# Folding the attention's keys and values into the edges' loop of a graph transformer layer

## What was changed

Constants, table and edges become one function, `graph`, in one block. The first stage makes only the table, the target scores and the stored transposed rows. Keys, values and `dots` move into the edges' loop: each pair of groups loads one stored tile again and takes it through three steps that lie one pair apart. The loop's first 108 groups carry the 50 tiles; `mix` is then computed before the last four groups. To make room, PSUM banks that were double (`pR`, `pkv`) or separate (`pA` and `pC`, `pR` and `pB`) become single or shared. The deviation of keys and values is taken by Ln and Exp instead of Sqrt. The copy of x with the output bias is dropped; the bias is added by a one-row matmul in the combining stage. The edges' preparation on VectorE now lies ahead of the nodes' loop.

```diff
-        constants(nc, ident, iota_row, iota_col, zeros, eps_col)
-        project_and_mix(...)
-        edges(...)
-        feed_forward(nc, xb_d, xnT_d, agg_d, mix, router, w1T, w3T, w2T, ident, eps_col, zeros, out)
+        graph(...)
+        feed_forward(nc, x, xnT_d, agg_d, mix, b_out, router, w1T, w3T, w2T, ident, eps_col, zeros, out)
...
-        pR, pA, pO, pC = [ps("R0"), ps("R1")], ps("A"), [ps("O0"), ps("O1")], ps("C")
-        pW = ps("W")
-        pB = ps("B")
+        pRB, pAC, pO, pW = ps("RB"), ps("AC"), [ps("O0"), ps("O1")], ps("W")
+        pK, pV, pD = ps("K"), ps("V"), ps("D")
+        pR, pB, pS = pRB[:, 0:ET * HT], pRB[:, ET * HT:ET * HT + 4 * H], pRB[0:1, ET * HT + 4 * H:ET * HT + 5 * H]
+        pA, pC = pAC[0:H, 0:2 * P], pAC[0:1, 2 * P:2 * P + DIM]
+        pT, pP = pO, [pK, pV]
...
+        def tile_of(i, b, d):
+            u, q = i + (b // 2 - d) // 2, (b // 2 - d) % 2
+            return u, q, not isinstance(i, int) or 0 <= 2 * u + q < NT
...
+            def load_again(u, q):                                              # SyncE, each even group
+                sp.wait_ge(low_ok, since(2 * u + q - 1))
+                hold(sp)
+                sp.dma_start(xT_again[:, q, :, :].rearrange("p k n -> p (k n)"), xnT_d[ds(2 * u + q, 1), :, :]...).then_inc(again_in[q], 16)
...
+            def low_again(u, q):                                               # VectorE
+                dve.tensor_tensor(xT_low[:, q, :, :], xT_again[:, q, :, :], xT_high[:, q, :, :].bitcast(F32), ALU.subtract).then_inc(low_ok, 1)
+            def variances(u, q):
+                dve.tensor_reduce(var[:, q, :], sq.rearrange("p (g d) -> p g d", d=MDIM), AX.X, ALU.add).then_inc(var_ok, 1)
+                dve.tensor_scalar(spread[:, q, :], var[:, q, :], 1.0 / MDIM, EPS, ALU.mult, ALU.add).then_inc(spread_ok, 1)
+                dve.tensor_tensor(scale[:, q, :], spread[:, q, 0:MHEADS], spread[:, q, MHEADS:GROUPS], ALU.mult).then_inc(scale_ok, 1)
+            def scale_keys(u, q):
+                dve.tensor_tensor(kn[:, q, :]..., pK[:, :]..., rr[:, q, :]..., ALU.mult).then_inc(kn_ok, 1)
...
+                if front and kv_there:                                         # VectorE's step, after the one-hot
+                    if b % 2:
+                        low_again(kv_u, kv_q)
+                    else:
+                        scale_keys(kv_u, kv_q)
                 if back:
...
+                    if front:
+                        dve.wait_ge(cd_up, g + 1)
                     dve.tensor_tensor(cs[:, cp, 0:DIM]..., pC..., fac[:, cp, :]..., ALU.mult).then_inc(cs_ok[cp], 1)
+                if front and b % 2 and var_there:
+                    variances(var_u, var_q)
...
+            def inverse_roots(u, q):                                           # ScalarE
+                act.activation(log_scale[:, q, :], scale[:, q, :], ACT.Ln).then_inc(log_ok, 1)
+                act.activation(rr[:, q, :], log_scale[:, q, :], ACT.Exp, scale=-0.5).then_inc(rr_ok, 1)
             def step(i, b, front, back, sums):
+                if front and b % 2 == 0:
+                    u, q, there = tile_of(i, b, 3)
+                    if there:
+                        inverse_roots(u, q)
                 if back:
                     weights(*before(i, b))
...
+                if front:
+                    u, q, there = tile_of(i, b, 2) if b % 2 else tile_of(i, b, 1)
+                    if there:
+                        (squares_and_values if b % 2 else high_again)(u, q)
...
             def step(i, b, front, back, carried):                              # TensorE
                 if front:
                     turn_ends(i, b)
                     scores(*after(i, b))
+                    pe.wait_ge(rscan_ok, g + 1)
+                    pe.wait_ge(lscan_ok, g + 1)
                 if carried:
                     carry(*before(*before(i, b)))
                 if front:
                     turn_back(i, b)
                 if back:
                     sums(*before(i, b))
                     add_carried(*before(i, b))
+                if front:
+                    t, q, there = tile_of(i, b, 3) if b % 2 else tile_of(i, b, 2)
+                    if there:
+                        (dots if b % 2 else keys_and_values)(t, q)
...
-                    last = pe.matmul(pm[b][:, 0:DIM], xT[:, t % B, k * P:(k + 1) * P], mix[:, k, :], start=(k == 0), stop=(k == KC - 1))
-                last.then_inc(mixed, 1)
+                    pe.matmul(pm[b][:, 0:DIM], xT[:, t % B, k * P:(k + 1) * P], mix[:, k, :], start=(k == 0), stop=False)
+                pe.matmul(pm[b][:, 0:DIM], ones[0:1, :], bias[:, :], start=False, stop=True).then_inc(mixed, 1)
```

More of the change, by code:

```diff
@@ L526, in edges, with at_home @@
-        indices_in, chain_in, small_in = sem("indices_in"), sem("chain_in"), sem("small_in")
+        pT, pP = pO, [pK, pV]
+        in_G = G[:, :, :, :].rearrange("p b t n -> p (b t n)")
+        homes = iter(range(0, NBUF * ET * ROW + 1, 2 * DIM))
+        def at_home(width):
+            first = next(homes)
+            for _ in range(-(-width // (2 * DIM)) - 1):
+                next(homes)
+            return in_G[:, first:first + width]
+        xt = at_home(XB * DIM).rearrange("p (b n) -> p b n", b=XB)
@@ new lines, in graph @@
+        xn, xT = (at_home(2 * DIM).rearrange("p (b n) -> p b n", b=2) for _ in range(2))
+        xT = xT.rearrange("p b (k n) -> p b k n", k=KC)
+        proj = at_home(2 * WID).rearrange("p (b n) -> p b n", b=2)
+        wn_T = at_home(KC * DIM).rearrange("p (k n) -> p k n", k=KC)
+        lr = at_home(KC * 2 * HT).rearrange("p (k n) -> p k n", k=KC)
+        wcat = at_home(KC * WID).rearrange("p (k n) -> p k n", k=KC)
+        wcat_high, wcat_low = sb("wcat_high", [P, KC, WID], F32R), sb("wcat_low", [P, KC, WID], F32R)
@@ new lines, in since, with groups, run @@
+        def since(count):
+            return max(count, 0) if isinstance(count, int) else count
+        def tile_of(i, b, d):
+            u, q = i + (b // 2 - d) // 2, (b // 2 - d) % 2
+            return u, q, not isinstance(i, int) or 0 <= 2 * u + q < NT
+        def groups(eng):
+            def run(body):
+                body(0)
+                body(1)
+                with eng.Fori(2, 25) as i:
+                    body(i)
+                body(25)
+                body(26)
+            return run
@@ L576, in load @@
                 sp.dma_start(erw[0:WINDOW, c, :], er_table[ds(w, WINDOW), :]).then_inc(feats_in[c], 16)
+            for b in range(2):
+                sp.wait_ge(proj_stored[b], 32 * TURNS)
+                sp.wait_ge(xT_stored[b], 16 * TURNS)
             load(0, 0, 0)
@@ L611, in _ @@
                     load_penalties(g + 2, c, u + 1)
+            groups(sp)(four_groups)
+            four_groups(NG // 4 - 1)
             for c in range(2):
@@ L651, in _, with moments, normalise, low_nodes @@
         def _(dve):
-            dve.wait_ge(indices_in, 64)
+            def moments(t):
+                b = t % 2
+                dve.wait_ge(x_in[t % XB], 16 * (t // XB) + 16)
+                dve.bn_stats(stats[:, b, :], xt[:, t % XB, :]).then_inc(stats_ok, 1)
+                dve.wait_ge(stats_ok, t + 1)
+                hold(dve)
+                dve.bn_aggr(mv[:, b, :], stats[:, b, :]).then_inc(mv_ok, 1)
+            def normalise(t):
+                b = t % 2
+                dve.wait_ge(sd_ok, t + 1)
+                dve.reciprocal(rs[:, b:b + 1], sd[:, b:b + 1]).then_inc(rs_ok, 1)
+                dve.wait_ge(rs_ok, t + 1)
+                dve.wait_ge(turned, since(t - 1))
+                dve.tensor_scalar(xn[:, b, :], xt[:, t % XB, :], mv[:, b, 0:1], rs[:, b:b + 1],
+                                  ALU.subtract, ALU.mult).then_inc(xn_ok, 1)
+            def low_nodes(t):
+                b = t % 2
+                dve.wait_ge(xT_high_ok, t + 1)
+                dve.wait_ge(projected, since(t - 1))
+                dve.tensor_tensor(xT_low[:, b, :, :].rearrange("p k n -> p (k n)"), pT[b][:, 0:KC * P],
+                                  xT_high[:, b, :, :].rearrange("p k n -> p (k n)").bitcast(F32), ALU.subtract).then_inc(xT_low_ok, 1)
+            for t in range(2):
+                moments(t)
+                normalise(t)
+            dve.wait_ge(indices_in, 48)
             n = 0
@@ L681, in _ @@
                 then(dve.tensor_scalar(a[:, :, :], a[:, :, :], -1.0, BIG, ALU.add, ALU.mult))
+            dve.wait_ge(scores_folded, 1)
+            for k in range(KC):
+                dve.tensor_copy(wcat[:, k, DIM:WID], pP[0][:, k * 2 * HT:(k + 1) * 2 * HT]).then_inc(wcat_ready, 1)
+            dve.wait_ge(high_weights, 1)
+            dve.tensor_tensor(wcat_low[:, :, :], wcat, wcat_high[:, :, :].bitcast(F32), ALU.subtract).then_inc(low_weights, 1)
+            low_nodes(0)
+            for t in range(NT):
+                if t + 2 < NT:
+                    moments(t + 2)
+                if t + 1 < NT:
+                    low_nodes(t + 1)
```

(120 more changed lines are left out.)

610 lines of the change are left out of this document (218 added, 392 removed).

## The computation

```
xn = layernorm(x)
# graph attention
feat = (xn @ W_n).reshape(N, 8, 32)
e = (einsum(el[src], mask) + einsum(er[dst], mask) + einsum(em, mask)) / 3     # el, er: feat times attn_l, attn_r
e = where(e > 0, e, 0.2 * e)
a = exp(e - segment_max(e, dst)[dst]);  a = a / segment_sum(a, dst)[dst]
rst = segment_sum(feat[src] * a[:, :, None], dst)
# linear attention
q, k, v = split(xn @ w_qkv.T);  k, v = instance_norm(k), instance_norm(v)      # 8 heads of 64
dots = einsum('bhnd,bhne->bhde', k, v)
mix = (einsum(q, dots) / N) @ w_out.T + b_out
x = x + rst + mix
x = x + experts(layernorm(x))
```

## The kernel as it stood

| what | value |
|---|---|
| median of 3 runs | 2328.94 us (2326.3 to 2329.53) |
| profiled execution | 2322.45 us, its span 2320.9 us |
| busy share of the span: PE, PEld, DVE, ACT, POOL | 86%, 72%, 72%, 46%, 52% |
| granted TensorE clock, mean | 0.888 of full speed |
| DMA | 420.91 MB, 181 GB/s over the span |

### Its profile

The page is one execution under the profiler, slowest core; times in us unless marked ns, Lnnn a source line. Parts: engine busy times, 40 slices in busy tenths (PEclk is TensorE's granted clock), DMA queues, the critical chain, the costliest instruction groups (busy, mean ns, idle before and its releaser), DMA issues. The chain is left out here.

```text
span 2320.9 us, 45883 instructions
## 1 busy us (share of the span) xinstructions
PE 2004.6 (86%) x12054; PEld 1679.2 (72%) x12054; DVE 1674.3 (72%) x4225; ACT 1068.7 (46%) x2281; POOL 1208.6 (52%) x1299
## 2 busy tenths in 40 slices
PE   4999938988888888989888867529999999999997
PEld 4888826666666666666666655429999999999996
DVE  4888857777777778777777688716666766667665
ACT  2555513333333333333333255416666666666664
POOL 2555546777777777777777407722222222222222
PEclk8999958788989888787888887559999999999998
DMA  6333356666666666666677468667777777777775
GB/s 217 110 111 109 99 159 183 191 197 191 194 193 196 194 192 197 189 193 191 198 194 195 136 188 251 215 162 194 186 186 184 193 191 189 185 191 196 189 185 141
DMA packets 251693, 420.91 MB, mean 181 GB/s; under 512 B 48934, under 2 KB 171884, under 8 KB 251524
## 3 DMA queue, kind: packets, MB, share of 16 engines
q1 hardware_dynamic: 184868, 257.78, 34.9%
q0 software_dynamic: 66784, 162.69, 29.9%
HBM read 342.42 MB, written 79.57 MB: 182 GB/s over the span
## 5 line engine op out<-in xcount | busy, mean ns | idle before, releaser
L633 POOL DMA_INDIRECT edge_G<-node_table,edge_idx x784 | 750.3, 957 | 244.3 <-issue 235.7
L1644 POOL DMA_INDIRECT out_x<-ffn_y,ffn_tags x108 | 200.4, 1856 | 583.1 <-ACT ffn_y L1754 556.1
L908 PE MATMUL edge_O<-edge_G,edge_oh 128*128 128x264 f32 x1568 | 472.7, 464 | 0.0
L908 PEld LDWEIGHTS edge_O<-edge_G,edge_oh 128*128 128x128 f32 x1568 | 354.0, 233 | 75.1 <-issue 0.5
L833 ACT ACTIVATE edge_W<-edge_q 128x56 f32<-128x56 f32 x112 | 24.8, 221 | 615.1 <-DVE edge_q L738 615.1
L872 PE MATMUL edge_R<-edge_erw,edge_oht 128*128 128x32 f32 x1582 | 218.5, 294 | 94.6 <-ACT edge_oht L806 94.3
L872 PEld LDWEIGHTS edge_R<-edge_erw,edge_oht 128*128 128x128 f32 x1582 | 210.2, 213 | 118.3 <-issue 71.2
L1657 DVE TENSOR_TENSOR ffn_w_low<-ffn_w_whole,ffn_w_high 128x1368 fp32r<-128x1368 f32 x165 | 265.7, 1637 | 26.0 <-ACT ffn_w_high L1740 26.0
L1740 ACT ACTIVATE ffn_w_high<-ffn_w_whole 128x1368 fp32r<-128x1368 f32 x165 | 228.6, 1385 | 7.8 <-DMA ffn_w_whole<-in_w2T 6.0
L753 DVE TENSOR_TENSOR edge_G<-edge_G,edge_W 128x1792 f32<-128x1792 f32 x112 | 225.6, 2014 | 0.2 <-ACT edge_W L833 0.2
L1689 DVE TENSOR_TENSOR ffn_h_low<-ffn_h,ffn_h_high 114x512 fp32r<-114x512 f32 x162 | 112.2, 692 | 113.3 <-ACT ffn_h_high L1772 113.3
(11 more groups left out here) (297 smaller groups left out, 5545.0 us busy)
## 6 DMA issues: line engine op xcount, KB each, us to landing
edge_dstb<-in_dst_cols SPq DMA_DIRECT2D x114, 448.0 KB
ffn_w_whole<-in_w1T SPq DMA_DIRECT2D x56, 684.0 KB, 4.9
ffn_w_whole<-in_w3T SPq DMA_DIRECT2D x56, 684.0 KB, 6.3
ffn_w_whole<-in_w2T SPq DMA_DIRECT2D x56, 684.0 KB
aggregate<-edge_osum SPq DMA_DIRECT2D x112, 132.0 KB, 2.3
ffn_xr<-rows_by_expert SPq DMA_DIRECT2D x56, 258.0 KB, 2.8
edge_G<-node_table,edge_idx POOLq DMA_INDIRECT x784
node_table<-proj_proj POOLq DMA_DIRECT2D x50, 144.0 KB, 2.1
```

What stands on the lines that cost most here:

```text
L633: pool.indirect_dma_start(G[:, b, t, :], None, table, bass.IndirectOffsetOnAxis(idx[:, half, b, t:t + 1], 0)).then_inc(gathered[b], 16)
L908: pe.matmul(pO[c][:, 0:AGG], oh[:, c, t, :], G[:, b, t, 0:AGG], start=(t == 0), stop=False)
L1644: pool.indirect_dma_start(out, bass.IndirectOffsetOnAxis(tags[:, b, tt, 0:1].bitcast(I32), 0), y[:, b, tt, :], None, bounds_check=NODES - ...
```

## Timing with the edit

The kernel now needs 3.0% more time.

The changed kernel takes 2396.45 us (median; 2394.16 to 2399.65) against 2327.62 us of the kernel before: ratio 1.0297, 95% interval 1.0279 to 1.0315. It is slower by 3%. The profiled execution has a span of 2395.1 us against 2320.9 us.

A forecast was written before the change was run, and what follows sets the result against it. GpSimd's gathers were taken to set the edges' loop before, with TensorE and VectorE exceeding or touching their 8.8 us a group after. 2329 - 125 (first stage) + 70 (loop) + 10 (matrix, bias) gave about 2284 us, likeliest 2225 to 2338.

The forecast's parts named there:

- The first stage without keys and values: Nodes' stage: 2.5 to 2.9 us a tile left, first gather near 185 instead of 312 us, about 125 us gained.
- The bias as a matmul and `mix` between the last groups: End of the edges' loop and combining stage: the matrix and the bias matmul cost about 10 us together.
- The edges' loop: Edges' loop: added TensorE and VectorE work makes 9.5 us a group, 0.65 us more on 104 groups, about 70 us lost.
- the wait of 0.6 us for the carry: Edges' loop: VectorE's wait counted beside its 8.3 us of work a group.
- A denser TensorE may be granted more than 0.85 of its clock.: Edges' loop: a higher granted clock gives back some of TensorE's added time; no separate size given.
- The strongest way to the other side: Edges' loop: single PSUM banks serialize TensorE and VectorE, 10.3 us a group, 150 us lost, 2364 us; no chance of its own.

## Afterwards

### Why the prediction was wrong

The change was forecast to gain 45 us (2284 us, range 2225 to 2338); it lost some 69 us. It moved keys and values out of the nodes' stage, where the kernel gained 148 us, and two costs of about equal size undid that: of the 141 us that the edges' loop lost, some 85 were a ring of waits between the engines, and of the 82 us that the combining stage lost, 80 were a one-row product with which TensorE's clock stayed at half speed. Each was needed for the kernel to be slower. With the bias product fed by 128 rows alone it took 2321.69 us, against 2322.33 us of the kernel before beside it; with the ring opened alone, by moving one ScalarE instruction ahead in its order, it took 2310.01 us against 2325.23 us.

The forecast had three terms and one remark on the clock.

1. **The first stage without keys and values: forecast 125 us gained, measured 148 us.** The mechanism was right. A tile takes about 2.4 us there (the table's stores of the 50 tiles start between 36.5 and 152.2 us), against 2.5 to 2.9 us assumed. Before the change it took about 5.0 us (39.5 to 285.4 us) and not the 5.4 us of the forecast, which counted as tiles also the 25 us from the last store to the first gather, in which the matrix `mix` was made; 10 us of these are left.

2. **The bias as a matmul and `mix` between the last groups: forecast 10 us lost together.** The first step that failed was to price the one-row product as work. The matrix makes the gathers pause once for 13.9 us, which alone is about that much; the combining stage lost 82 us beside it. As work the product is cheap: fed by 128 rows with the same columns and the same result, it left the kernel at 2321.69 us, ratio 0.999 (0.9976 to 1.0005), and the stage at 151 us, against 150 us without any bias product and 231 us with one row. With the one row the granted clock was 0.50, its lower level of 1.2 GHz, during the whole stage, and TensorE, which had idle time there before (113.5 of 150 us busy), became its bound (215 of 231 us busy). The Trainium skill, in "TensorE: Matmul & The Clock Gate", Part 1, section "What's actually happening", says that the gate goes by how busy the engine has been recently; the trace does not agree for this stage if busy means that matmuls are running, as TensorE was busy 79.92 of the first 80 us at 0.50, and the measurement decides. That the one row keeps the clock down in this stage is shown by changing nothing but the operands of this product; why the chip does so is not. The loop has one-row products too, of 0.71 us in each group, and at those of one group (816 to 818 us) the clock was 1.00.

3. **The edges' loop: forecast 70 us lost at 9.5 us a group, measured 141.5 us at 10.2 us.** The sum of each engine's work was about right: TensorE was busy 9.3 us a group (825.18 of 900 us), VectorE 8.0 us, where 9.5 and 8.3 us had been added up (keys, values and their products, put at 3.4 us of TensorE a tile, take 2.9 and 1.0 us). The second step that failed was to let these busy times set the loop, with only the wait of 0.6 us for the carry beside them. The loop was set by a ring. VectorE's q, the scores less the running maxima, releases ScalarE's weights; in ScalarE's order the next group's one-hot stands behind these; TensorE's scores wait for the one-hot, and then come sums, and every second group the keys and values; only then are the ends turned (transposed) that VectorE needs for the running maxima and the next q. In every second group TensorE idled 1.4 us for the one-hot, its clock fell soon after, the 14 sums took 4.87 instead of 3.38 us, and VectorE then idled 3.7 us. With nothing but the one-hot moved ahead of the weights, first to last gather fell from 1140 to 1056 us, which is 9.4 us a group and so what the engines' work had been added up to, and the whole kernel to 2310.01 us (ratio 0.9938, 0.9921 to 0.9956). So about 85 of the 141 us were the ring with the fallen clock in it (5 of them through a shorter pause for the matrix); how much of this is the clock alone was not separated. Of the 57 us that are left, 9 are what remains of that pause, and 48 are left by subtraction, at a TensorE busy 96% of the time; that they are its added work is argued from that share, not isolated.

4. **"A denser TensorE may be granted more than 0.85 of its clock."** True on the average of the loop (0.91 to 0.92), and no help while the ring kept one idle stretch in each pair. It went the other way as well: with 8 of the 12 matmuls for keys and values left out, the clock was 0.84, and of 92 us of work (8 x 0.23 us x 50 tiles) only 25 us came back.

The strongest way to the other side had been that single PSUM banks put the engines in series, at 10.3 us a group and 2364 us. That its size for the loop came out was luck: without any keys and values, but with these banks, all gathers but the last group's took 988 us, where the kernel before took 990. ScalarE's table loads for Ln and Exp, two of 1.28 us in each pair, were the next suspect. The Trainium skill, in "ScalarE: Activation LUTs", section "Table sets: the hidden batching unit", says that ln and then exp need one load, as one set has both; in this trace each of the two functions was preceded by a load of its own, 50 times each. They were harmless all the same: with Copy in place of both functions the gathers took 1138 us instead of 1140.

Whether the two mends, the 128-row bias product and the moved one-hot, add up in one kernel was not tried.

### What to carry to other kernels

Before work is moved into a loop where an engine "has room", follow one round of hand-overs through all engines and look for an order inside an engine (here a one-hot that needs nothing of the group, behind weights that need its last result) that closes a ring; added work can count in full there, whatever the engines' busy shares say. After a change, compare every stage by its first and last instruction, also those that it hardly touches, and read the granted clock of each. When an experiment leaves a remainder, look for a single long wait before it is put down to a mechanism: here 12 us that looked like the price of shared banks were one pause of 13 us. A matmul that looks almost free by its columns can cost its whole stage the clock; a product of one row is to be looked at in this way first.

### What the runs showed of the hardware

- A one-row product of 1.14 us in each 4.32 us tile went together with a granted clock of 0.50 through 231 us, also where TensorE was busy 79.92 of 80 us; the same columns fed by 128 rows went with 0.88 and 151 us. One-row products of 0.71 us a group in the edges' loop do not always go with it: at those of one group the clock was 1.00 (816 to 818 us).
- In the loop an idle stretch of 1.4 us on TensorE was followed, when it was busy again, by a fall of the clock to 0.50, and the 14 sums there took 4.87 instead of 3.38 us. With this idle stretch gone the clock of the loop was 0.95 instead of 0.92.
- Less work on TensorE can go with less clock: 0.92 with 12 matmuls for keys and values a tile, 0.84 with 4, at nearly the same busy time (643 and 641 of 700 us).
- Ln and Exp in one loop brought a table load of 1.28 us ahead of each, 50 of each in the kernel.
